# Nine expert jobs for eight, a later start of four slots under way, and an order made from other instruction paces

**Profiler page.** One profiled execution on the slowest core, in us unless ns is written; L12 is line 12 of the kernel. 1 busy time (PEld: TensorE's weight loads), 2 busy tenths in 40 slices (PEclk: granted clock), 3 DMA queues, 4 the chain that ended last, 5 costly groups with the idle time before them and its releaser, 6 DMA issues.

```text
span 1415.5 us, 29549 instructions
## 1 busy us (share of the span) xinstructions
PE 1241.4 (88%) x8300; PEld 1046.9 (74%) x8300; DVE 778.7 (55%) x1723; ACT 656.4 (46%) x2052; POOL 793.1 (56%) x1274
## 2 busy tenths in 40 slices
PE   3999999899998898899899998989999898998870
PEld 2766777677766676668677886779988798998870
DVE  4888879887895577686477554724322301232110
ACT  2333331556543445457425583647565422563350
POOL 2665548664477468558357773756654563333424
PEclk9999999999999689899889997969788878799995
DMA  4700001112201112213212222223333512344452
GB/s 126 218 1 0 1 7 43 53 50 72 60 25 56 44 50 64 62 59 94 73 58 62 76 75 63 78 76 100 95 96 104 164 46 75 93 130 130 124 157 74
DMA packets 117625, 107.37 MB, mean 76 GB/s; under 512 B 15540, under 2 KB 88541, under 8 KB 117469
## 3 DMA queue, kind: packets, MB, share of 16 engines
q1 hardware_dynamic: 106704, 88.01, 22.2%
q0 software_dynamic: 8192, 16.79, 4.1%
q10 hardware_dynamic: 2573, 0.69, 0.2%
HBM read 76.73 MB, written 28.70 MB: 74 GB/s over the span
## 4 chain that ended last, share of the span: by engine, by line
PE 57%; POOL 13%; issue 9%; DVE 8%; ACT 5%; another core or an unknown queue 3%; DMA 2%; ACTq 1%; SPq 1%; DVEq 0%; POOLq 0%
PE bank L1242 12%; PE bank L1229 11%; PE bank L1121 9%; POOL acc L877 8%; PE bank L1268 7%; PE bank L1165 4%; PE bank L1192 2%; DVE term L1420 2%; PE bank L1108 2%; PE bank L1206 1%; PE bank L1222 1%; POOL mom L842 1%; PE bank L1133 1%; PE bank L1274 1%
## 5 line engine op out<-in xcount | busy, mean ns | idle before, releaser
L1121 PE MATMUL bank<-esel 128*128 128x256 f32 x1916 | 318.4, 304 | 0.0
L877 POOL TENSOR_TENSOR acc<-acc,term 128x512 f32<-128x512 f32 x219 | 285.1, 1302 | 40.3 <-DVE term L1420 14.2
L1121 PEld LDWEIGHTS bank<-esel 128*128 128x128 f32 x1916 | 267.7, 198 | 31.9 <-issue 28.5
L1268 PEld LDWEIGHTS bank<-hid,abcT 128*128 128x128 f32 x1024 | 184.6, 222 | 84.7 <-ACT hid L1083 55.9
L1268 PE MATMUL bank<-hid,abcT 128*128 128x16 f32 x1024 | 187.8, 260 | 35.6 <-ACT hid L1083 32.5
L1083 ACT ACTIVATE hid<-bank 128x16 f32<-128x16 f32 x512 | 93.8, 183 | 244.4 <-PE bank L1268 193.9
L1242 PE MATMUL bank<-w,hT 128*128 x1088 | 185.4, 303 | 15.1 <-issue 8.3
L917 POOL DMA_INDIRECT back<-sorted_y,slot_i x128 | 125.8, 983 | 123.1 <-DMA back<-sorted_y,slot_i 44.7
L1063 ACT ACTIVATE hT<-bank,b1T 128x128 f32<-128x128 f32 x544 | 162.8, 372 | 68.8 <-PE bank L1229 58.1
L1420 DVE TENSOR_TENSOR term<-bank,V 128x512 f32<-128x512 f32 x251 | 165.9, 682 | 40.2 <-POOL acc L877 13.5
L1391 DVE SCALAR_TENSOR_TENSOR made<-bank,qkvb,K 128x512 f32<-128x512 f32 x251 | 169.5, 741 | 27.5 <-PE bank L1165 8.9
(11 more groups left out here) (176 smaller groups left out, 2074.5 us busy)
## 6 DMA issues: line engine op xcount, KB each, us to landing
w1b<-in_W SPq DMA_DIRECT2D x130, 256.0 KB
K<-in_W SPq DMA_DIRECT2D x54, 256.0 KB
xsb<-sorted_x SPq DMA_DIRECT2D x184, 64.0 KB
sorted_y<-ysb SPq DMA_DIRECT2D x136, 64.0 KB
X<-in_x SPq DMA_DIRECT2D x64, 64.0 KB
out_x<-X SPq DMA_DIRECT2D x64, 64.0 KB
sorted_x<-K SPq DMA_DIRECT2D x14, 256.0 KB, 3.6
sorted_y<-made SPq DMA_DIRECT2D x48, 64.0 KB
```

The costliest lines, as they stand in the source:

```text
L877: nc.gpsimd.tensor_tensor(acc[:], acc[:] if k > 1 else term[0][:], term[k % NTERM][:], ALU.add).then_inc(S["terms_added"], 1)
L1121: nc.tensor.matmul(bank[b][:, 0:256], tile(esel, 0), esel[:, 0:256], start=True, stop=True, skip_group_check=True)
L1268: nc.tensor.matmul(bank[6 + u][:, k * NB:(k + 1) * NB], abcT[:, 0:D], prev, start=False, stop=True, skip_group_check=True).then_inc(S["ste ...
```

**Timings so far.**

- median of 3 runs: 1425.69 us (1416.37 to 1426.87)
- profiled execution: 1417.51 us, span 1415.5 us
- TensorE busy: 1241.4 us (88%), fillers 318.4 us of it
- VectorE, ScalarE, GpSimd busy: 778.7, 656.4, 793.1 us
- mean granted TensorE clock: 0.909
- chain that ended last: PE 57%, POOL 13%, issue 9%, DVE 8%, ACT 5%

**Task.**

```python
x = x + attn_a(layernorm(x))   # 11 scales, taps at offsets tau * 2^j: local and causal
x = x + ffn(layernorm(x))      # top-1 of 8 experts: 128 -> 512 -> gelu -> 128
x = x + attn_b(layernorm(x))   # a recurrence of 512 steps, see below
x = x + ffn(layernorm(x))      # the same experts again

def step(h, xb_t):             # attn_b: h is (batch, 128)
    h = jnp.tanh(h @ A.T + xb_t)
    return (h, h @ C.T)

top1 = jnp.argmax(gate_logits, axis=-1)
for e in range(8):             # ffn
    h = gelu(x @ W1[e] + b1[e]); y = h @ W2[e] + b2[e]
    out = jnp.where(top1 == e, y, out)
```

**Patch.** The 32 chunks of the two passes are divided into nine jobs. The last holds two chunks (8 tiles, 15 slots) where it held four (16 tiles, 23 slots); the jobs together have 191 slots where they had 184. Four slots are under way from the sixth job on, where it was the fifth. Five paces of the table are others, and the wait that the scheduler puts between groups of three scatters or gathers is now counted when the next one becomes ready and no longer when it is chosen. Nothing else in what an instruction does is changed; the order on all engines and the number and places of fillers follow from the table.

```diff
-JOB = [job(range(0, 4)), job(range(4, 7)), job(range(7, 10), range(0, 1)), job(range(10, 13), range(1, 2)),
-       job(range(13, 15), range(2, 4)), job(range(15, 16), range(4, 6)), job((), range(6, 12)), job((), range(12, 16))]
+JOB = [job(range(0, 4)), job(range(4, 7)), job(range(7, 9), range(0, 1)), job(range(9, 11), range(1, 3)),
+       job(range(11, 14), range(3, 4)), job(range(14, 16)), job((), range(4, 10)), job((), range(10, 14)),
+       job((), range(14, 16))]
...
-WIDE_JOB = 4
+WIDE_JOB = 5
...
-    rows=(0.42, 0.60), rxb=(0.93, 1.06), ry=(0.92, 1.06), step=(0.22, 0.33), turn=(0.12, 0.27), xT=(0.45, 0.60),
+    rows=(0.42, 0.60), rxb=(0.93, 1.06), ry=(0.92, 1.06), step=(0.15, 0.36), turn=(0.12, 0.27), xT=(0.45, 0.60),
...
-    rstats=(0.78, 0.87), rstats2=(0.78, 0.87), shift=(0.99, 1.07), slots=(2.20, 2.20), texp=(4.00, 4.00), term=(0.605, 0.68),
-    wshift=(0.30, 0.36), xstats=(0.77, 0.86), yadd=(0.21, 0.28),
+    rstats=(0.78, 0.87), rstats2=(0.78, 0.87), shift=(0.99, 1.07), slots=(1.80, 1.88), texp=(1.50, 1.58), term=(0.605, 0.68),
+    wshift=(0.50, 0.56), xstats=(0.77, 0.86), yadd=(0.21, 0.28),
...
-TABLE_US, TURN_US, LOOK_US, DAWDLE = 1.283, 0.0, 0.15, 50.0
+TABLE_US, LOOK_US, DAWDLE, LANDED_US = 1.283, 0.15, 50.0, 0.3
...
+def lag(todo, x, y):
+
+    if todo[x].engine != todo[y].engine:
+        return hop(todo, x, y)
+    what, n, k = y
+    if x[0] == what and (what == "scatter" and n >= LIMIT_SCATTER or what == "gather" and n >= LIMIT_GATHER):
+        if k and k % TOGETHER == 0:
+            return todo[x].took + LANDS[what] + LANDED_US
+    return todo[x].pace
...
-        if what in ("scatter", "gather") and n >= (LIMIT_SCATTER if what == "scatter" else LIMIT_GATHER) and k and k % TOGETHER == 0:
-            at = max(at, begin[what, n, k - 1] + todo[key].took + LANDS[what] + 0.3)
-        if what == "step" and order["PE"] and order["PE"][-1][0] != "step":
-            at = max(at, free["PE"] + TURN_US)
...
-                can[f][y] = max(begin[z] + (todo[z].pace if todo[z].engine == f else hop(todo, z, y)) for z in todo[y].after)
+                can[f][y] = max(begin[z] + lag(todo, z, y) for z in todo[y].after)
```

**Effect.** New time over old: 0.9754, so faster.

The changed kernel takes 1383.29 us, the median of ten runs (1370.64 to 1400.93), where the kernel before took 1425.14 us beside it. The ratio is 0.9754, with a 95% interval of 0.9691 to 0.9818. A ratio here compares only the executions of each kernel that lie within 1.5% of its fastest, so it is not the quotient of the two medians.

What follows compares the result with a forecast made beforehand. Near the end the recurrence and the expert jobs were taken to take turns on TensorE, followed by a tail that cannot overlap the recurrence. Net 45 - 16 + 14, some 43 us: 1425.69 becomes about 1383 us, between 1350 and 1422.

Steps and rivals of the forecast that it cites:

- The step on the tail: Behind the recurrence, the scatters, slots and gathers of a last job half as large: 45 us less.
- The step on the starved recurrence: Fillers ahead of the last chunk's entry into the recurrence, 14.76 us: most expected to go, counted as 14 us gained.
- The step on the extra slots: Seven more slots in all, rounding slots for the ninth job, at 2.35 us each: 16 us against the change.
- The way to the other side: More expert work before the recurrence's end slows it by one chunk, 44 us: 1440 us; slower by over 1% 0.12.

**Why the forecast time was right and its reasons were not.**

**The main cause.** The forecast was 1383 us and the median 1383.29 us. That agreement is luck: the gain did not come from where the forecast took it. It comes from how the first five jobs divide the chunks; not from the small last job, the ninth job, the paces or the later start of four slots. With eight jobs, the first five those of the changed kernel and the last two those of the kernel before (the new paces and the later start kept), the kernel took 1379.73 us, 0.9789 of the kernel before (0.9711 to 0.9866). The whole change gave 0.9754 (0.9691 to 0.9818). The new division with the old paces gave 0.9773, the new paces with the old division 0.9977, and the change with four slots from the fifth job on, as before, 0.9690. The new first five jobs with the old end and the old paces together were not run. Nor are they enough with any end: with the last two jobs put together the ratio was 1.0074.

**What happens early.** The first two jobs hold the same chunks before and after, so what differs there is order alone. Windows of the attention's additions on GpSimd, and of TensorE's fillers, before:

```profile
0.00:400.00 400.00, 149.20 (x114) 0.99 0.20 56
...
400.00:560.00 160.00, 45.49 (x260) 37.98 (x260) 0.88 0.17 50
```

and after:

```profile
0.00:400.00 400.00, 134.45 (x103) 0.99 0.21 59
...
400.00:560.00 160.00, 24.62 (x139) 19.30 (x138) 0.98 0.23 65
```

Before, the attention runs ahead: 114 additions by 400 us and 21 slots. From 400 to 560 us TensorE then runs 260 fillers. After, the attention has done 103 by 400 us and has caught up at 560, with 151 in both kernels; the slots and the recurrence have gone ahead beside it, with 41 slots for 33 and 91 steps for 42, and 139 fillers. This reads as two kinds of work that fill each other's waits when they are spread over the same time. The lead holds in every run with the new first five jobs (87 to 95 steps at 560 us) and in none with the old ones (42 to 47). That the lead is what makes the gain is argued from this and was not tried alone; with the last two jobs put together the lead was there (41 slots, 89 steps) and the gain was not.

The scheduler takes the piece with the longest chain of work behind it. By its own table, a plan and no measurement, the old division ranks the first addition of the attention's seventh chunk behind three of the first job's 23 slots, the new one behind eleven. That this rank is what turned the order was not tried by itself.

**The step on the tail.** The prediction took 45 us off the tail, the work behind the recurrence, for a last job half as large. That stretch did fall by 42 us (159 to 117), so the size was right. (One reading in it was short: the sixteenth gather before starts at 1407.61 us, so the 16 end at 1408.55 and not at 1405.73.) The step that failed is counting it as gain. With only the last job cut in two the stretch fell by 29 us, the recurrence ended 40 us later in an execution that was 11 us longer, and the time did not move (0.9992). With the second pass's end divided 4, 4, 4 the last job is as large as before, 165 us follow the recurrence, and the ratio is 0.9797. Recurrence and slots share TensorE, and in these traces what one ends sooner the other ends later. What counts, then, is how much of both is left. At 1200 us before and after had done the same 457 steps, and 53 slots were left against 41; twelve at 2.35 us are 28 us of the 29 between the traces. That this fits so closely is again in part luck: with the new division and the old paces 42 slots were left at 459 steps, eleven fewer or 26 us, and the span was 42 us shorter.

**The step on the starved recurrence.** The prediction expected most of a 14.76 us wait, filled by fillers ahead of a late chunk's entry into the recurrence, to go. The fillers went, the starvation did not. Before, the recurrence stood still from 1166.8 to 1189.5 us, after from 1158.3 to 1184.1. The timeline of the changed kernel at that entry, the normalisations on ScalarE and then, on TensorE, the transposes and the product with B:

```profile
1154.29 0.88 ACT L976 ACTIVATE rxn<-X,rnm,rrs 128x128 f32<-128x128 f32 x2
...
1174.87 0.60 PE L1116 MATMUL bank<-cst,rxn 128*128 128x128 f32 x4
...
1183.19 1.06 PE L1262 MATMUL bank<-xrT,abcT 128*128 128x128 f32 x8
```

The chunk is normalised at 1155.17 us and is transposed 19.7 us later, since TensorE's list has slots of the seventh job in between. Here the recurrence is starved by the order and not by a late input. The prediction also called the chunk the last to enter; in the kernel before it is the last but one, and the last enters at 1220 us.

**The step on the extra slots.** Seven more slots were counted as 16 us against the change. With nine jobs and a 4, 4, 4 end the ratio is 0.9797, with eight and the old end 0.9789: a price of 16 us, 0.011, lies within their intervals and is neither shown nor excluded.

**The way to the other side.** The prediction's way to a loss was that expert work holds up the recurrence by some 44 us and gives the shorter tail back, 1440 us. Part of it happened: the recurrence ended 13 us later in the changed kernel, and with only the last job cut in two 40 us later, where the time was the old one and not longer. A loss came another way: with the last two jobs put together, six chunks in all, the recurrence ended 76 us sooner than in the changed kernel, but no slot was finished from 1060 to 1150 us, 61 us of fillers ran there, and the ratio was 1.0074. Why that job's work came so late was not followed. So the early lead can go with a badly cut end, and the change's end does not lose it.

**What stays open.** The granted clock is part of the gain, and how much was not isolated. From 400 to 560 us it is 0.88 before and 0.98 after, between the engine's two levels, 1.2 GHz (0.5) and 2.4 GHz (1.0). The recurrence's 1024 matmuls, the same in both, go with it on the page, before:

```profile
L1268 PE MATMUL bank<-hid,abcT 128*128 128x16 f32 x1024 | 187.8, 260 | 35.6 <-ACT hid L1083 32.5
```

and after:

```profile
L1276 PE MATMUL bank<-hid,abcT 128*128 128x16 f32 x1024 | 173.6, 246 | 42.4 <-ACT hid L1091 23.7
```

They are busy 14 us less. The share can be large. Over 25 executions of the unchanged kernel before on one chip, the time falls by about 11 us for each 0.01 of mean granted clock. On that chip the new division with the old paces had a mean clock of 0.927 against 0.912; by that slope, an estimate, some 17 us of the 35 between the two means go with the clock. On two other chips, by the same slope, with the 4, 4, 4 end (0.943 against 0.920) it is about 24 of 27 us, and with the old end behind the new first five jobs (0.938 against 0.917) about 23 of 29. But a higher clock alone is not enough: the new paces with the old division had 0.930 in the mean of ten, about as much as the whole change (0.928), and took 1408.00 us where the kernel before took 1417.58 beside it. Whether the new order gains by the overlap itself or by the clock that comes with it, these runs do not separate.

The Trainium skill's TensorE: Matmul & The Clock Gate, in the section "HAM oscillation — how this bites in real kernels", says that waits of the engine bring the slow level back. The two traces go that way, with TensorE idle for 16.7 of these 160 us before and for 9.7 after; but with the new paces and the old division it was idle for 22.9 us there at a clock of 0.94, so the sum of the waits does not set the clock by itself, and no run here isolates what did.

**What to carry to other kernels.**

Where one static order is made of several streams that share an engine, an edit further on in the plan can act at its beginning: compare how much of each stream is done at a few times, before reading the tail. A tail that is shorter in the trace is a gain only if no other stream ends later for it. Set the granted clock of each run beside its time, since an order can gain by it too. A total that comes out as forecast proves no term of the sum; undo the parts one at a time, since here the part that looked like the cause moved nothing by itself.

**What the runs showed that was not expected.**

The kernel before, unchanged, took from 1398.48 us, at a mean granted clock of 0.928, to 1441.61 us, at 0.892, in 25 executions on one chip. These 43 us are as much as the change is worth. The Trainium skill's TensorE: Matmul & The Clock Gate, in the section "What's actually happening", has the clock at one of two levels by how busy the engine has lately been; a mean of 0.91 is then a mixture of both, and the trace agrees, with no level recorded but 0.5 and 1.0.
